# An adaptive-layernorm attention layer on 8 cores: input layouts, load order and the placing of small work in the opening

**Profile.** One profiled execution on the slowest core, in us unless ns is written; L12 is line 12 of the kernel. 1 busy time (PEld: TensorE's weight loads), 2 busy tenths in 40 slices (PEclk: granted clock), 3 DMA queues, 4 the chain that ended last, 5 costly groups with the idle time before them and its releaser, 6 DMA issues. The chain is left out here.

```text
span 253.6 us, 4088 instructions; the slowest of 8 cores (238.8 to 253.6 us)
## 1 busy us (share of the span) xinstructions
PE 240.5 (95%) x1340; PEld 215.0 (85%) x1340; DVE 191.8 (76%) x342; ACT 135.5 (53%) x266; POOL 156.1 (62%) x139
## 2 busy tenths in 40 slices
PE   6799699999999999999999999999999999999984
PEld 4767587898999998999899889999899898888872
DVE  3585969899987488918994689948894996895474
ACT  5176666626563475427652756347544663872441
POOL 2050637698875766778558867796669846857200
PEclk9688888888888888888888888888899999999999
DMA  5998253760265314440454025321530154110001
GB/s 135 216 265 273 59 142 97 219 167 0 52 173 131 99 41 109 119 128 5 105 141 128 0 55 154 83 83 41 149 88 16 44 148 103 43 43 0 3 1 41
DMA packets 22213, 24.72 MB, mean 97 GB/s; under 512 B 3904, under 2 KB 16688, under 8 KB 22192
## 3 DMA queue, kind: packets, MB, share of 16 engines
q1 hardware_dynamic: 22048, 24.46, 36.4%
q10 hardware_dynamic: 144, 0.00, 0.0%
HBM read 13.70 MB, written 0.26 MB: 55 GB/s over the span
## 5 line engine op out<-in xcount | busy, mean ns | idle before, releaser
L249 POOL TENSOR_TENSOR turn<-turn,swapped 128x512 f32<-128x512 f32 x31 | 41.4, 1336 | 23.4 <-DMA swapped<-turn 23.3
L254 POOL TENSOR_TENSOR kT_lo<-turn,kT_hi 128x512 fp32r<-128x512 f32 x29 | 39.1, 1356 | 19.3 <-ACT kT_hi L691 19.1
L892 DVE SCALAR_TENSOR_TENSOR turn<-work,bk_t,rot_k 128x1024 f32<-128x1024 f32 x32 | 40.9, 1278 | 4.8 <-PE work L411 2.9
L679 ACT ACTIVATE probs<-probs,neg_max 128x512 f32<-128x512 f32 (+1 forms) x32 | 30.0, 938 | 21.9 <-DVE neg_max L882 21.3
L882 DVE CUSTOM_DVE_ANT_0 probs<-scores,mask_t 128x512 f32<-128x512 f32 (+1 forms) x32 | 30.3, 952 | 6.7 <-PE scores L447 6.6
L911 DVE TENSOR_TENSOR gT_lo<-work,gT_hi 128x512 fp32r<-128x512 f32 x15 | 10.3, 690 | 26.1 <-ACT gT_hi L701 26.1
L701 ACT ACTIVATE gT_hi<-work 128x512 fp32r<-128x512 f32 x15 | 9.0, 599 | 34.6 <-PE work L481 34.6
L684 ACT ACTIVATE pT_early_hi<-turned 128x512 fp32r<-128x512 f32 x32 | 19.0, 597 | 12.7 <-PE turned L465 12.6
L481 PE MATMUL work<-pT_early_hi,h_tok_hi 128*128 128x512 f32 (+1 forms) x64 | 24.6, 384 | 0.4 <-DVE pT_early_lo L906 0.4
L906 DVE TENSOR_TENSOR pT_early_lo<-turned,pT_early_hi 128x512 fp32r<-128x512 f32 x32 | 21.6, 684 | 3.0 <-ACT pT_early_hi L684 2.9
L481 PE MATMUL work<-pT_early_hi,h_tok_lo 128*128 128x512 f32 (+1 forms) x64 | 23.8, 373 | 0.0
(11 more groups left out here) (183 smaller groups left out, 657.4 us busy)
## 6 DMA issues: line engine op xcount, KB each, us to landing
swapped<-turn SPq DMA_DIRECT2D x64, 128.0 KB, 2.3
wk_raw<-in_L_attn_Wk SPq DMA_DIRECT2D x8, 256.0 KB, 2.9
wq_raw<-in_L_attn_Wq SPq DMA_DIRECT2D x8, 256.0 KB, 3.7
swapped_q<-turn_q SPq DMA_DIRECT2D x32, 64.0 KB, 2.0
wv_raw<-in_L_attn_Wv SPq DMA_DIRECT2D x8, 256.0 KB, 3.0
wo_raw<-in_L_attn_Wo SPq DMA_DIRECT2D x8, 256.0 KB, 3.3
swapped<-in_x SPq DMA_DIRECT2D x4, 256.0 KB, 5.5
wmod_late<-in_L_wmod SPq DMA_DIRECT2D x2, 512.0 KB, 9.7
```

What stands on the lines that cost most here:

```text
L249: engine.tensor_tensor(k_turned(h % 2, c), k_turned(h % 2, c), swapped[:, h % 2, c, :], ALU.add).then_inc(k_added, 1)
L254: engine.tensor_tensor(kT[1][:, h % 2, at], k_turned(h % 2, c), kT[0][:, h % 2, at], ALU.subtract).then_inc(k_lo, 1)
L679: nc.scalar.activation(prob_tile(t), prob_tile(t), ACT.Exp, bias=neg_max[:, h % 2, t:t + 1], scale=-1.0, accum_out=row_sum[:, h % 2, t:t + ...
L892: nc.vector.scalar_tensor_tensor(out=turn[:, h % 2, c], in0=src, scalar=bk[:, h:h + 1], in1=rot_k[:, :, c * CH:(c + 1) * CH], op0=ALU.add, ...
```

**Starting point.**

| what | value |
|---|---|
| time, median of 3 runs | 246.62 us (245.89 to 246.79) |
| the profiled execution: its own time is the span of its slowest core | 253.6 us |
| spans of the other seven cores in it | 238.8 to 251.4 us |
| median span and granted TensorE clock, cores 0 to 3 | 241.9 us, 0.981 |
| median span and granted TensorE clock, cores 4 to 7 | 248.0 us, 0.920 |
| TensorE busy, core 4 | 240.5 us, 95% |
| VectorE / ScalarE / Pool busy, core 4 | 76% / 53% / 62% |

**Task.**

```python
mod = (_silu(c) @ wmod).reshape(2, 6, 1, -1)             # c: [2, 256], wmod: [256, 1536]
sa, ca, ga, sb, cb, gb = (mod[:, i] for i in range(6))
ga = (2 * (ga >= 0) - 1) * maximum(abs(ga), 0.25)        # gb likewise
h = layernorm(x) * (1 + ca) + sa                         # x: [2, 1024, 256]
x = x + ga * attention(h)      # 16 heads of 128, rotary q and k, causal mask, biases, output projection
h = layernorm(x) * (1 + cb) + sb
x = x + gb * ffn(h)            # W_base + shared low-rank path + top-2 of 6 routed low-rank experts
```

**Modification.** The host lays out `x`, `x_own`, `wmod`, the weights, the rotation tables and the small feed-forward weights so that each partition of a load is one contiguous piece, and packs the three bias tables, the two low-rank up weights and the three down weights into one array each. The first block of `wmod` is issued from ScalarE's queue; blocks 1 and 2 move from before the tables to the end of the opening's loads on the sync queue. The gate rows leave the opening: TensorE makes them at the end of step 0 in a `work` bank, and VectorE copies them out instead of ScalarE. On VectorE the SiLU goes ahead of the first statistics. ScalarE takes the modulation columns instead of VectorE. The first token group's high half is cut in two around `root(1)`. The low halves of the first token group go from VectorE to Pool, one ahead of Pool's normalisation of tile 6 and one behind it, with a semaphore for each group.

```diff
             load_tokens(0)
             load_tokens(1)
-            load_modulation(0)
+            sp.dma_start(ident[:, :], dram["ident"]).then_inc(ident_in, 16)
             load_tokens(2)
             load_tokens(3)
-            sp.dma_start(ident[:, :], dram["ident"]).then_inc(ident_in, 16)
             load("k", 0)
             load("q", 0)
-            sp.dma_start(bk[:, :], dram["L0_attn_bk"]).then_inc(tables_in, 16)
-            sp.dma_start(bq[:, :], dram["L0_attn_bq"]).then_inc(tables_in, 16)
-            load_modulation(1)
-            load_modulation(2)
-            sp.dma_start(rot_k[:, :, 0:CH], rot_k_v[:, :, 0:CH]).then_inc(tables_in, 16)
...
+            sp.dma_start(biases[:, :, :], dram["biases"]).then_inc(tables_in, 16)
+            sp.dma_start(rot_k[:, :, 0:CH], dram["rot_k"][0]).then_inc(tables_in, 16)
+            sp.dma_start(rot_q[:, :, :], dram["rot_q"]).then_inc(tables_in, 16)
+            sp.dma_start(rot_k[:, :, CH:N], dram["rot_k"][1]).then_inc(late_table_in, 16)
             sp.dma_start(mask[:, N - CH:N], dram["mask"]).then_inc(mask_in, 16)
-            sp.dma_start(bv[:, :], dram["L0_attn_bv"]).then_inc(mask_in, 16)
             load("k", 1)
             load("q", 1)
+            for n in (1, 2):
+                sp.dma_start(wmod[n], dram["L0_wmod"][n]).then_inc(wmod_in[n], 16)
...
-            def gate_row(n):
...
+            def gate_rows_of_both():
+
+                out_ps = claim("gates", 0)
+                pe.wait_ge(c_rows_ok, 1)
+                for n, (i, at) in enumerate(((1, 0), (2, DIM))):
+                    pe.wait_ge(wmod_in[i], 16)
+                    for k in range(KC):
+                        mm = nc.tensor.matmul(out_ps[:, n * DIM:(n + 1) * DIM], c_rows[:, k, :], wmod[i][:, k, at:at + DIM],
+                                              start=k == 0, stop=k == KC - 1)
+                mm.then_inc(work_ready, 1)
...
             keys(0, 0)
-            pe.wait_ge(c_rows_ok, 1)
-            gate_row(GA)
-            gate_row(GB)
             queries(0)
...
                     keys(h + 2, 1)
+                    if h == 0:
+                        gate_rows_of_both()
...
             act.dma_start(c_col[:, :], dram["c"]).then_inc(c_in, 16)
+            act.dma_start(wmod[0], dram["L0_wmod"][0]).then_inc(wmod_in[0], 16)
...
             split_hi("k", 0)
+            take_columns()
+            tokens_hi(0, range(1))
             root(1)
-            tokens_hi(0)
+            tokens_hi(0, range(1, KC))
             normalise(7)
             split_hi("q", 0)
             tokens_hi(1)
             tokens_lo(1)
-            act.wait_ge(mod_ready, 2)
-            nc.scalar.activation(mod[:, :, :].rearrange("p a c -> p (a c)"), row_ps[:, :], ACT.Copy).then_inc(mod_ok, 1)
...
-            statistics(0)
             dve.wait_ge(silu_ok, 1)
...
             nc.vector.tensor_tensor(c_silu[:, :], c_exp[:, :], c_col[:, :], ALU.mult).then_inc(silu_ok, 1)
+            statistics(0)
             scale_and_shift(0)
             normalise(2)
             normalise(3)
-            dve.wait_ge(silu_ok, 4)
-            nc.vector.tensor_copy(c_rows[:, :, :], c_silu[:, :].unsqueeze(2).broadcast_to([P, KC, P])).then_inc(c_rows_ok, 1)
             statistics(1)
-            take_columns()
+            dve.wait_ge(col_ok, 2)
+            tokens_rest_of(0, range(1))
             scale_and_shift(1)
             normalise(4)
             normalise(5)
-            tokens_rest_of(0)
-            tokens_lo(0)
+            tokens_rest_of(0, range(1, KC))
             tokens_rest_of(1)
-            dve.wait_ge(tables_in, 16 * 4)
+            dve.wait_ge(silu_ok, 4)
+            nc.vector.tensor_copy(c_rows[:, :, :], c_silu[:, :].unsqueeze(2).broadcast_to([P, KC, P])).then_inc(c_rows_ok, 1)
+            dve.wait_ge(tables_in, 16 * 3)
...
+                    if h == 0:
+                        take_gates()
...
+            def tokens_lo(k):
+                pool.wait_ge(hT_rest, k + 1)
+                nc.gpsimd.tensor_scalar(hT[1][:, k, 0:CH], tokens_rest[k], mod_col[:, 0, SHIFT, k:k + 1], None, ALU.add).then_inc(hT_lo[0], 1)
...
             split_lo("k", 0)
+            pool.wait_ge(col_ok, 2)
+            tokens_lo(0)
             pool.wait_ge(norm_ok, 2)
             nc.gpsimd.tensor_scalar(x_sb[:, 6, :], x_sb[:, 6, :], rstd[:, 6:7], shift[:, 6:7], ALU.mult, ALU.add).then_inc(xn_pool, 1)
+            tokens_lo(1)
             split_lo("q", 0)
...
+def laid_out(w):
+    out = {}
+    for n in "kqv":
+        out[f"L0_attn_W{n}"] = w[f"L0_attn_W{n}"].reshape(KC, P, HEADS // 2, PAIR).transpose(2, 1, 0, 3)
+    out["L0_attn_Wo"] = w["L0_attn_Wo"].reshape(HEADS // 2, 2, P, DIM).transpose(0, 2, 1, 3)
+    out["L0_wmod"] = w["L0_wmod"].reshape(KC, P, 3, CH).transpose(2, 1, 0, 3)
...
```

More of the change, by code:

```diff
@@ L39 @@
 STEPS = range(-2, HEADS - 2)
-LATE_LOADS, LATE_STEPS = 8, range(2, 6)
+LATE_LOADS, LATE_STEPS = 5, range(2, 5)
 GATE_STEPS = 5
@@ L56, in work_order @@
                 uses += [("g0", h // 2), ("g1", h // 2)]
+        if h == 0:
+            uses += [("gates", 0)]
     h = HEADS
@@ L108, in build @@
         ident, ones, eps = sb("ident_t", [P, P]), sb("ones", [P, P]), sb("eps", [P, 1])
-        bq, bk, bv = (sb(n, [P, HEADS]) for n in ("bq_t", "bk_t", "bv_t"))
+        biases = sb("biases", [P, 3, HEADS])
+        bq, bk, bv = (biases[:, n] for n in range(3))
         bo_row, b_base_row = sb("bo_row", [P, DIM]), sb("b_base_row", [P, DIM])
@@ L162, in build @@
             "stats_ok", "mv_ok", "std_ok", "rstd_ok", "norm_ok"))
-        xn_act, xn_dve, xn_pool, hT_ready, hT_hi, hT_rest, hT_lo, htok_ready, htok_ok = (sem(n) for n in (
-            "xn_act", "xn_dve", "xn_pool", "hT_ready", "hT_hi", "hT_rest", "hT_lo", "htok_ready", "htok_ok"))
+        xn_act, xn_dve, xn_pool, hT_ready, hT_hi, hT_rest, htok_ready, htok_ok = (sem(n) for n in (
+            "xn_act", "xn_dve", "xn_pool", "hT_ready", "hT_hi", "hT_rest", "htok_ready", "htok_ok"))
+        hT_lo = [sem(f"hT_lo{g}") for g in range(GROUPS)]
         work_ready, work_freed = sem("work_ready"), sem("work_freed")
@@ L219, in k_turned @@
             return turn[:, g, c, 0, :]
-        def columns(name, pair):
-            return dram[name].rearrange("(k p) n -> p k n", p=P)[:, :, pair * PAIR:(pair + 1) * PAIR]
         def weight_source(n, pair):
-            if n == "o":
-                return dram["L0_attn_Wo"].rearrange("(h d) n -> d h n", d=DH)[:, 2 * pair:2 * pair + 2, :]
-            return columns({"k": "L0_attn_Wk", "q": "L0_attn_Wq", "v": "L0_attn_Wv"}[n], pair)
+            return dram[f"L0_attn_W{n}"][pair]
         def weight_at(n, x, h, k, cols):
@@ L265, in load @@
                 sp.dma_start(raw[n][:], weight_source(n, pair)).then_inc(w_in[n], 16)
-            x_v = dram["x"].rearrange("(t p) c -> p t c", p=P)
-            rot_k_v = dram["rot_k"].rearrange("a p n -> p a n")
-            wmod_v = dram["L0_wmod"].rearrange("(k p) n -> p k n", p=P)
             def load_tokens(i):
-                sp.dma_start(x_sb[:, 2 * i:2 * i + 2], x_v[:, 2 * i:2 * i + 2]).then_inc(x_in[i], 16)
-            def load_modulation(n):
-                sp.dma_start(wmod[n], wmod_v[:, :, n * CH:(n + 1) * CH]).then_inc(wmod_in[n], 16)
+                sp.dma_start(x_sb[:, 2 * i:2 * i + 2], dram["x"][:, 2 * i:2 * i + 2]).then_inc(x_in[i], 16)
             load_tokens(0)
             load_tokens(1)
-            load_modulation(0)
+            sp.dma_start(ident[:, :], dram["ident"]).then_inc(ident_in, 16)
             load_tokens(2)
             load_tokens(3)
-            sp.dma_start(ident[:, :], dram["ident"]).then_inc(ident_in, 16)
             load("k", 0)
             load("q", 0)
-            sp.dma_start(bk[:, :], dram["L0_attn_bk"]).then_inc(tables_in, 16)
-            sp.dma_start(bq[:, :], dram["L0_attn_bq"]).then_inc(tables_in, 16)
-            load_modulation(1)
-            load_modulation(2)
-            sp.dma_start(rot_k[:, :, 0:CH], rot_k_v[:, :, 0:CH]).then_inc(tables_in, 16)
-            sp.dma_start(rot_q[:, :, :], dram["rot_q"].rearrange("a p n -> p a n")).then_inc(tables_in, 16)
-            sp.dma_start(rot_k[:, :, CH:N], rot_k_v[:, :, CH:N]).then_inc(late_table_in, 16)
+            sp.dma_start(biases[:, :, :], dram["biases"]).then_inc(tables_in, 16)
+            sp.dma_start(rot_k[:, :, 0:CH], dram["rot_k"][0]).then_inc(tables_in, 16)
+            sp.dma_start(rot_q[:, :, :], dram["rot_q"]).then_inc(tables_in, 16)
+            sp.dma_start(rot_k[:, :, CH:N], dram["rot_k"][1]).then_inc(late_table_in, 16)
             sp.dma_start(mask[:, N - CH:N], dram["mask"]).then_inc(mask_in, 16)
-            sp.dma_start(bv[:, :], dram["L0_attn_bv"]).then_inc(mask_in, 16)
             load("k", 1)
             load("q", 1)
+            for n in (1, 2):
+                sp.dma_start(wmod[n], dram["L0_wmod"][n]).then_inc(wmod_in[n], 16)
             late_loads = [
@@ L298, in _ @@
```

(70 more changed lines are left out.)

**Outcome.** Run time went up by 0.62%.

The changed kernel takes 248.31 us (median of 20 runs, 246.94 to 249.49) beside 247.07 us before (20 runs): the ratio is 1.0062, with a 95% interval from 1.0038 to 1.0086. It is slower by 0.6%, where 245.3 us was forecast.

The account below looks back on a forecast made before the run. TensorE, busy for 95% of the span, was taken to bound the kernel. The second turning's 1.0 us plus the closed pause's 0.6 less 0.3 for the gate copy gave 1.3 us, so 245.3 us, range 243.0 to 247.4.

Parts of the forecast that it names:

- The pause of 0.60 us ahead of the first scores: TensorE's pause in the opening: tables awaited by VectorE for 1.91 us come earlier and it closes, a gain of 0.6 us.
- The second turning: TensorE's work on the second token tiles, at about 15 us: put 1 us earlier, a gain of 1.0 us.
- The first modulation block: Opening, awaited by TensorE for 2.75 us: on its own queue estimated to land 1.5 us earlier.
- the first key weights: Opening, awaited by ScalarE for 4.75 us: should land about 2 us earlier.
- Pool's first low half, ahead of tile 6: Opening, on Pool: about 1.3 us, now ahead of tile 6 (0.69 us), takes back part of the earlier start.
- The gate rows, 1.89 us: They leave the place ahead of the queries but return in full in step 0, where TensorE has no pause: nothing gained.
- its charge of 0.3 us: Gate copy on VectorE in a busy step: estimated at 0.65 us, of which 0.3 us is charged as loss.
- The forecast's strongest way to a slower time, 248.2 us: Opening: Pool halves and delayed first tokens keep tile 6 and queries late; gate rows purely add 1.89 us. Chance of slower 0.18.

**Why the prediction was wrong.**

The main cause: the opening became about 6 us slower, and a stall around 150 us, worth 3.4 to 4.4 us, went away at the same time. Most of the 6 us comes from two late modulation blocks that stood in the sync queue ahead of the first urgent copies. Measured by single edits: with Pool's three scalings moved back to step 8 the changed kernel takes 252.87 us, 2.4% over the kernel before (interval 1.7 to 3.2%). That is the opening's loss with the stall in both. With the two late modulation blocks issued ahead of the second key and query weights it takes 243.70 us, a ratio of 0.988 instead of 1.006, which is 4.5 us of 247. With the tokens laid out as before it takes 246.30 us, 0.999 instead of 1.006, which is 1.7 us. The two together are 6.2 us, the whole loss within these intervals. With those two and the scalings put back it takes 245.11 us, a ratio of 0.997 (0.991 to 1.002): the rest of the change is neutral within 1%.

Point by point:

1. **The pause of 0.60 us ahead of the first scores was to close. Wrong, and the costliest step.** The forecast saw that the tables would land earlier and did not ask what the freed place in the queue does to what comes after. The late modulation blocks, 1 MB, were moved behind a load that waits for Pool's low half of the query weights. They were held 5.3 us with it on core 1 and were issued at 20.16 us, and the swaps that head 0 needs (copies of the rotation's halves), issued at 22.08 us, stood behind them. The swap took 6.9 us from issue to use instead of 3.2 before, and TensorE's pause grew to 3.90 us; in the median of the cores it grew from 1.66 to 3.19 us. The trace of before had what was needed: the wait of that load in the sync queue, 4.2 us on core 1, and the swaps right behind it.

2. **The second turning, TensorE's transposition of the second four token tiles, was to come 1 us earlier, as the first transfers land earlier. Wrong.** It came at 17.4 us in the median of the cores instead of 15.3. The first modulation block did land earlier on four cores (products from 7.2 to 8.3 us), but on the other four at 10.5 us or later; the first key weights, forecast 2 us earlier, were split at 12.8 us in the median instead of 12.1. The larger part is the layout called contiguous: a load of two token tiles had been one piece of 256 KB and became 128 pieces of 2 KB at every 8 KB. With the tokens' old layout alone put back the products began by 7.9 us on every core and the second turning at 15.8 us. That is still no gain on 15.3; what holds the rest was not separated. The forecast read the change's word "contiguous" and not the address of each load.

3. **Pool's first low half, ahead of tile 6, was to take back part. Right in kind.** The forecast put a half at 1.3 us; on core 1 the two take 1.61 and 1.56 us on Pool, tile 6 is normalised at 16.43 us instead of 13.19, and TensorE waits 0.56 us for it.

4. **The gate rows, 1.89 us, were to come back in full in step 0, with nothing gained. Right in kind.** They take 1.89 us there too, and head 1 follows head 0 by 15.8 us after, 14.1 before. With the tokens, the late blocks and the scalings put back it follows by 15.2 us, so that the rows and their copy cost 1.1 us there and not 1.89. The copy on VectorE, for which the forecast had an estimate of 0.65 us and no row, took 0.67 us; its charge of 0.3 us was not measured by itself.

5. **What the forecast did not have at all: the stall.** The forecast took TensorE on core 1 to run almost without a pause. A low half of the queries, 0.40 to 1.52 us for every other head, took 7.2 us on VectorE while Pool ran its scalings and the operations behind them without a gap. TensorE idled 2.2 us and ran at a granted clock of 0.65 to 0.67 over the ten microseconds from 150 us on core 1, where 1.00 (2.4 GHz) is usual and 0.5 is the lower level of 1.2 GHz; on two cores the clock stayed at 1.00, and the way from head 10 to head 12 grew by 2.5 us over the 23.9 without the stall, on core 1 by 5.2. A line that only counts loads moved the scalings one step earlier, and the stall was gone. In the kernel before, this move alone gives 243.98 us, a ratio of 0.986 (0.977 to 0.996).

6. **The forecast's strongest way to a slower time, 248.2 us, met the time by luck and not by the cause.** It held a late tile 6, late queries and the gate rows responsible, and 1.89 us onto the 246.62 us before are 248.5, not 248.2. The kernel that keeps the gate rows in step 0 and the halves ahead of tile 6, with the other three things put back, is neutral, and the 248.31 us are a sum of a loss of about 6 and a gain of about 4.

On the first point: the Trainium skill, page "DMA: Bandwidth & Descriptors", section "Queues, rings and completion order", states that on each DMA engine descriptors are consumed in ring order. The trace agrees: with the blocks issued at 10.5 us the first swap, issued 0.2 us earlier than in the changed kernel, was used 3.0 instead of 6.9 us after its issue.

**What to carry to other kernels.**

Before moving a load, read the waits of the queue that issues it: what stands behind a load that waits is held with it, and when the wait ends all of it can stand in front of the next urgent transfer. "Contiguous" is a property of one load, not of an array: write down the piece and its stride for each load of the loop. When constants that place small work are derived from counts of loads, look in the diff for what they shift, and in the trace for any instruction many times longer than its median, since its disappearance can hide a loss elsewhere.

**What the runs showed of the hardware.**

VectorE's subtraction with both operands in SBUF (0.42 us when free) took 7.18 to 7.21 us on six cores of the kernel before, and 7.19 to 7.21 us on all eight cores of both changed kernels with the scalings back in step 8. In all 22 cases Pool's row ran on without a pause through five more instructions, until one pause of 0.08 us, and VectorE's instruction ended about 0.2 us behind that pause. The Trainium skill, page "SBUF — State Buffer", section "Who interferes with whom", states that a VectorE instruction with two SBUF inputs contends with a GpSimd instruction that reads SBUF. It calls the shared ports an exclusive lock, and of VectorE's two-port modes it says that whoever issues first holds them for the whole instruction. The trace agrees that one shuts the other out, but the wait did not end with the instruction that held the ports: on core 1 it went on through five of Pool's instructions that began after it, from 145.80 to 152.02 us. The measurement decides: the loser can wait for a gap, not only for the end of one instruction. That the ports are what it waited for is argued from the page; the runs show only that the place of Pool's work sets the wait. Why the same half was let in between two Pool instructions at other times (0.50 us at 140.54 us on core 3 after) stays open.

With tokens in pieces of 2 KB at every 8 KB, loaded by eight cores at once, the cores moved 204, 219 and 229 GB/s each from 2 to 10 us (medians of three kernels), with pieces of 1 KB without gaps 243 and 244 (two kernels). Which part of the memory's path loses it was not tried.
